# An adaLN transformer layer on 8 cores: constants in one transfer, output banks divided anew between two engines, and an rsqrt placed before a wait

### What does this kernel compute?

```python
mod = (silu(c) @ wmod).reshape(B, 6, 1, -1)
sa, ca, ga, sb, cb, gb = (mod[:, i] for i in range(6))
ga = (2 * (ga >= 0) - 1) * maximum(abs(ga), 0.25)          # and gb likewise
h = layernorm(x) * (1 + ca) + sa
q, k, v = h @ Wq, h @ Wk, h @ Wv                            # 8 heads of 128
ret = (q k^T / sqrt(128) * decay[head]) v                   # causal, decay gamma_h^(n-m)
x = x + ga * ((silu(h @ W_G) * groupnorm(ret)) @ W_O)
h = layernorm(x) * (1 + cb) + sb
hidden = h @ W1 + b1                                        # 1024 -> 4096
q = hidden + (cos(th) * wr + sin(th) * wi) * 0.1 * wi * sin(th + 0.1 * hidden)
x = x + gb * (relu(q) @ W2 + b2)                            # 4096 -> 1024
```

### Which lines change?

- The identity, `c`, the decay column and the four vectors of the feed-forward stage come in one transfer of 128 x 208 words; before they were seven transfers, four of them behind the tables. `ones_f`, before a transfer, is set by POOL.
- The tables `qtab` and `mtab` are issued on SP behind the 16 modulation loads instead of on ACT near the start.
- The columns of `1 + ca` are formed in two halves in two banks, and ACT waits for the first half alone.
- In the feed-forward stage the accumulators 0 and 2 are read by DVE, 1 and 3 by ACT.
- POOL computes the layer norm's rsqrt for tile 1 before it waits for the last output projection and loads the last quarter of W1. The last group norm is applied at step 0 instead of 1.
- At the end, the last three steps of W2 are done accumulator by accumulator, each with its own signal; POOL does the last addition of accumulator 1.

```diff
--- before.py
+++ after.py
@@ -28,16 +28,23 @@
...
-    cst["id_bf"] = np.eye(128, dtype=np.float32).astype(ml_dtypes.bfloat16)
-    cst["ones_f"] = np.ones((128, 128), np.float32)
...
-    cst["gkcol"] = np.stack([GAMMAS[h] ** (128 - n) for h in range(8)], axis=1).astype(np.float32)
...
+def small_pack(c, b1, th, wr, wi):
+
+
+    n = np.arange(128, dtype=np.float64)
+    ident = np.eye(128, dtype=np.float32).astype(ml_dtypes.bfloat16).view(np.float32)
+    gk = np.stack([GAMMAS[h] ** (128 - n) for h in range(8)], axis=1).astype(np.float32)
+    cols = [v.reshape(-1, 128).T for v in (b1, th, wr, wi)]
+    return np.ascontiguousarray(np.concatenate([ident, c.reshape(8, 128).T, gk] + cols, axis=1))
@@ -208,13 +211,15 @@
...
         def sync_program(e):
-            e.dma_start(ccol[:, :], c_h).then_inc(*m.up("c_in", step=16))
+            e.dma_start(pack[:, :], pack_h).then_inc(*m.up("pack_in", step=16))
             for i in range(16):
                 if i >= 6:
                     e.wait_ge(*m.at("acc_sc", i - 6))
                 e.dma_start(wms[i % 6][:, :], wm_h[(i % 8) * 128:(i % 8 + 1) * 128,
                                                    (i // 8) * 1024:(i // 8 + 1) * 1024]
                             ).then_inc(*m.up(f"wms{i % 6}_in", i, 16))
+            for dst, src in [(qtab, "qtab"), (mtab, "mtab")]:
+                e.dma_start(dst[:, :], cst_h[src]).then_inc(*m.up("tab_in", step=16))

@@ -236,7 +241,10 @@
             for tau in range(NG):
                 for j in range(4):
                     i, hf = 2 * tau + j // 2, j % 2
-                    e.wait_ge(*m.at("out_ready" if tau + 1 < NG else "out_last", (tau, j)))
+                    if tau + 1 < NG or j == 1:
+                        e.wait_ge(*m.at("out_ready", (tau, j)))
+                    else:
+                        e.wait_ge(*m.at("out_last", j))
                     e.dma_start(out_h[i * 128:(i + 1) * 128, hf * 512:(hf + 1) * 512],
                                 osb[:, j * 512:(j + 1) * 512]
@@ -327,6 +335,7 @@
                                 W2_h[f * 128:(f + 1) * 128, :]
                                 ).then_inc(*m.up(f"w2q{qt}_in", step=16))

+            e.memset(ones_f[:, :], 1.0)
             e.memset(neghalf[:, :], -0.5).then_inc(*m.up("pool_const"))
             x_in(0)
             x_in(1)
@@ -392,11 +401,12 @@
             gate(15)
             e.wait_ge(*m.at("ret_mm", (15, 1)))
             w2_load(3, range(8))
-            e.wait_ge(*m.at("wo_mm", (15, 1)))
-            w1_load(3, range(8))
             for tau in range(NG):
                 if tau + 1 < NG:
                     ln_rstd("ln2", tau + 1)
+                    if tau == 0:
+                        e.wait_ge(*m.at("wo_mm", (15, 1)))
+                        w1_load(3, range(8))
                 else:
                     for j in range(4):
                         i, hf = 2 * tau + j // 2, j % 2
@@ -404,12 +414,16 @@
                                         xbf[:, i * 1024 + hf * 512:i * 1024 + (hf + 1) * 512],
                                         gbb2[:, hf * 512:(hf + 1) * 512], ALU.add
                                         ).then_inc(*m.up("xb", j))
+                    e.wait_ge(*m.at("xb", 1))
+                    e.wait_ge(*m.at("o_scaled", (tau, 1)))
+                    e.tensor_tensor(osb[:, 512:1024], osb[:, 512:1024], xb[:, 512:1024], ALU.add
+                                    ).then_inc(*m.up("out_ready", (tau, 1)))
                     continue
                 for j in range(4):
                     i, hf = 2 * tau + j // 2, j % 2
                     o = osb[:, j * 512:(j + 1) * 512]
-                    e.wait_ge(*m.at("o_scaled" if j < 2 else "o_copied", (tau, j)))
-                    if j >= 2:
+                    e.wait_ge(*m.at("o_scaled" if j % 2 == 0 else "o_copied", (tau, j)))
+                    if j % 2:
                         step(e.tensor_mul(o, o, gab[:, hf * 512:(hf + 1) * 512]), ("om", tau, j))
                     step(e.tensor_tensor(o, o, gbb2[:, hf * 512:(hf + 1) * 512], ALU.add),
                          ("ob", tau, j))
@@ -537,13 +551,15 @@
                                   start=True, stop=True)
                 mm.then_inc(*m.up(name))

-            e.wait_ge(*m.at("const_in"))
+            e.wait_ge(*m.at("pack_in"))
+            e.wait_ge(*m.at("pool_const"))
             ln_transposes("ln1", 0, 0, trb)
             ln_transposes("ln1", 0, 1, ret0_b)
             e.wait_ge(*m.at("acc_sc", 7))
             columns(acc_sc, score[0], range(0, 8), "sa_cols_mm")
             e.wait_ge(*m.at("acc_sc", 15))
-            columns(acc_sc, score[0], range(8, 16), "sc_cols_mm")
+            columns(acc_sc, score[0], range(8, 12), "ca_low_mm")
+            columns(acc_sc, score[1], range(12, 16), "ca_high_mm")
@@ -619,7 +635,15 @@
                     elif g >= 1:
                         wo(c0 - 2 + (s - 16) // 2, s % 2)

-            for n in range(NSTEP + LAG):
+            def ffn2(k, j):
+                f, t, hf = k % NF, j // 2, j % 2
+                return e.matmul(acc[j][:, :],
+                                actb[:, (k % 4) * 256 + t * 128:(k % 4) * 256 + (t + 1) * 128],
+                                w2q[f // 8][:, (f % 8) * 1024 + hf * 512:
+                                            (f % 8) * 1024 + (hf + 1) * 512],
+                                start=(f == 0), stop=(f == NF - 1))
+
+            for n in range(NSTEP):
                 tau, f = n // NF, n % NF
                 if n < NSTEP:
                     if n == 5:
@@ -646,25 +670,27 @@
                                       h2[tau % 2][:, dk * 256:(dk + 1) * 256],
                                       start=(dk == 0), stop=(dk == 7))
                     mm.then_inc(*m.up("ffn1", n))
-                if n >= LAG:
+                if LAG <= n < NSTEP:
                     k = n - LAG
                     tau, f = k // NF, k % NF
                     if tau == 0 and f % 8 == 0:
                         e.wait_ge(*m.at(f"w2q{f // 8}_in"))
                     e.wait_ge(*m.at("act", k))
                     for j in range(4):
-                        t, hf = j // 2, j % 2
                         if f == 0:
                             if tau == 0:
-                                e.wait_ge(*m.at("retn", (15, hf)))
+                                e.wait_ge(*m.at("retn", (15, j % 2)))
                             else:
-                                e.wait_ge(*m.at("o_scaled" if j < 2 else "o_copied", (tau - 1, j)))
-                        mm = e.matmul(acc[j][:, :],
-                                      actb[:, (k % 4) * 256 + t * 128:(k % 4) * 256 + (t + 1) * 128],
-                                      w2q[f // 8][:, (f % 8) * 1024 + hf * 512:
-                                                  (f % 8) * 1024 + (hf + 1) * 512],
-                                      start=(f == 0), stop=(f == NF - 1))
+                                e.wait_ge(*m.at("o_scaled" if j % 2 == 0 else "o_copied",
+                                                (tau - 1, j)))
+                        mm = ffn2(k, j)
                     mm.then_inc(*m.up("ffn2", k))
+            for j in range(4):
+                for k in range(NSTEP - LAG, NSTEP):
+                    if j == 0:
+                        e.wait_ge(*m.at("act", k))
+                    mm = ffn2(k, j)
+                mm.then_inc(*m.up("ffn2_last", j))
...
         def scalar_program(e):
@@ -674,7 +700,7 @@
                 e.wait_ge(*m.at("tr_mm", (ln, g, r)))
                 if r == 0:
                     if ln == "ln1":
-                        e.wait_ge(*m.at("sc_cols"))
+                        e.wait_ge(*m.at("sc_cols" if g else "ca_low"))
                         if g >= 2:
                             e.wait_ge(*m.at("g_mm", (g - 2, 3)))
@@ -739,16 +765,9 @@
                 e.activation(gatedT[:, (c % 2) * 1024:(c % 2 + 1) * 1024], trb[:, :], AF.Copy
                              ).then_inc(*m.up("gT", c))

-            for dst, src in [(id_bf, "id_bf"), (ones_f, "ones_f")]:
-                e.dma_start(dst[:, :], cst_h[src]).then_inc(*m.up("const_in", step=16))
-            e.wait_ge(*m.at("c_in"))
-            e.activation(silu[:, :], ccol[:, :], AF.Silu).then_inc(*m.up("silu"))
-            for dst, src in [(qtab, "qtab"), (mtab, "mtab"), (gkcol, "gkcol")]:
-                e.dma_start(dst[:, :], cst_h[src]).then_inc(*m.up("tab_in", step=16))
-            for dst, src in [(b1c, b1_h), (qp["th"], th_h), (qp["wr"], wr_h), (qp["wi"], wi_h)]:
-                e.dma_start(dst[:, :], src).then_inc(*m.up("vec_in", step=16))
+            e.wait_ge(*m.at("pack_in"))
+            e.activation(silu[:, :], ccol, AF.Silu).then_inc(*m.up("silu"))
             hT("ln1", 0, 0)
-            e.wait_ge(*m.at("tab_in"))
@@ -811,7 +830,7 @@
                 if n >= LAG + NF - 1 and (n - LAG) % NF == NF - 1 and n - LAG < NSTEP - 1:
                     tau = (n - LAG) // NF
```

(81 more changed lines are left out.)

### What did one profiled run look like?

One profiled execution on the slowest core, in us unless ns is written; L12 is line 12 of the kernel. 1 busy time (PEld: TensorE's weight loads), 2 busy tenths in 40 slices (PEclk: granted clock), 3 DMA queues, 4 the chain that ended last, 5 costly groups with the idle time before them and its releaser, 6 DMA issues.

```text
span 916.1 us, 17753 instructions; the slowest of 8 cores (912.1 to 916.1 us)
## 1 busy us (share of the span) xinstructions
PE 809.8 (88%) x5846; PEld 551.0 (60%) x5936; DVE 543.4 (59%) x1344; ACT 305.7 (33%) x659; POOL 259.6 (28%) x323
## 2 busy tenths in 40 slices
PE   0366766999999999999969999999999999999996
PEld 0353543767576757575646666666666666666663
DVE  3632579779797466656534745647456474564655
ACT  0012414263535153634232242423433324233321
POOL 1202303263555143357220502305023050130610
PEclk9998979899999899999989999999999999999998
DMA  8999764454441026369980100001000010000101
GB/s 225 237 165 171 152 184 123 123 151 112 116 116 24 2 26 107 55 83 167 171 133 2 47 1 14 36 1 48 1 13 35 1 47 1 13 36 1 47 1 47
DMA packets 28169, 69.48 MB, mean 76 GB/s; under 512 B 4016, under 2 KB 4144, under 8 KB 28080
## 3 DMA queue, kind: packets, MB, share of 16 engines
q0 software_dynamic: 13824, 29.37, 20.6%
q1 hardware_dynamic: 12960, 38.28, 13.6%
q10 hardware_dynamic: 1296, 0.69, 0.3%
HBM read 89.30 MB, written 8.39 MB: 107 GB/s over the span
## 4 chain that ended last, share of the span: by engine, by line
PE 78%; DMA 10%; DVE 6%; issue 3%; POOL 1%; ACT 1%; DVEq 0%; SPq 0%; ACTq 0%; POOLq 0%
PE dense L643 24%; PE ret L662 12%; PE score L662 12%; PE dense L447 10%; PE dense L433 9%; PE dense L460 6%; DMA wk_bf<-L_attn_Wk 3%; DMA wms<-L_wmod 3%; DMA wg_bf<-L_attn_W_G 2%; PE trb L472 1%; DVE osb L1084 1%; DVE lnst L834 1%; PE ret L505 1%; PE ret L509 1%; PE score L490 1%
## 5 line engine op out<-in xcount | busy, mean ns | idle before, releaser
L643 PE MATMUL dense<-h,w1q 128*128 128x256 bf16 x2048 | 265.9, 273 | 7.6 <-DVE tb L1065 7.6
L643 PEld LDWEIGHTS dense<-h,w1q 128*128 128x128 bf16 x2048 | 200.1, 98 | 81.7 <-issue 8.1
L809 ACT ACTIVATE sinb<-dense,betac 128x256 bf16<-128x256 f32 x256 | 121.6, 475 | 305.3 <-PE dense L643 294.2
L1065 DVE SCALAR_TENSOR_TENSOR tb<-sinb,acol,dense 128x256 f32<-128x256 bf16 x256 | 122.1, 477 | 167.9 <-ACT sinb L809 167.8
L662 PE MATMUL score<-w2q,actb 128*128 128x512 bf16 x477 | 146.1, 379 | 10.2 <-DVE osb L1084 6.3
L662 PE MATMUL ret<-w2q,actb 128*128 128x512 bf16 x489 | 147.8, 380 | 1.2
L1071 DVE TENSOR_SCALAR actb<-tb,b1c 128x256 bf16<-128x256 f32 x256 | 111.2, 434 | 28.6 <-DVE tb L1065 1.4
L414 POOL TENSOR_TENSOR osb<-osb,gbb 128x512 f32<-128x512 f32 x28 | 35.5, 1266 | 308.3 <-DVE osb L1084 306.3
L662 PEld LDWEIGHTS ret<-w2q,actb 128*128 128x128 bf16 x512 | 50.2, 98 | 59.5 <-issue 0.6
L460 PE MATMUL dense<-wo_bf,gatedT 128*128 128x512 bf16 x248 | 60.6, 387 | 7.6 <-DVE wo_bf L867 7.2
L447 PE MATMUL dense<-wg_bf,h 128*128 128x512 bf16 x248 | 61.4, 387 | 3.9 <-DMA wg_bf<-L_attn_W_G 3.5
(11 more groups left out here) (117 smaller groups left out, 894.1 us busy)
## 6 DMA issues: line engine op xcount, KB each, us to landing
ring<-L_wmod SPq DMA_DIRECT2D x32, 512.0 KB, 5.3
wms<-L_wmod SPq DMA_DIRECT2D x16, 512.0 KB, 10.6
w1q<-L_ffn_W POOLq DMA_DIRECT2D x32, 256.0 KB, 11.2
w2q<-L_ffn_W POOLq DMA_DIRECT2D x32, 256.0 KB, 18.4
OUT<-osb SPq DMA_DIRECT2D x32, 256.0 KB, 2.0
xbf<-L_attn_X POOLq DMA_DIRECT2D x16, 256.0 KB, 8.7
ring<-L_attn_W_O SPq DMA_DIRECT2D x8, 512.0 KB, 5.3
wq_bf<-L_attn_Wq POOLq DMA_DIRECT2D x4, 512.0 KB, 12.2
```

The source lines that it names most:

```text
L643: mm = e.matmul(b[:, 0:256], w1q[f // 8][:, dk * 1024 + (f % 8) * 128: dk * 1024 + (f % 8 + 1) * 128], h2[tau % 2][:, dk * 256:(dk + 1) * ...
L809: e.activation(sinb[:, (n % 4) * 256:(n % 4 + 1) * 256], bank("t", n)[:, 0:256], AF.Sin, bias=betac[:, f:f + 1], scale=0.1).then_inc(*m.up ...
L1065: e.scalar_tensor_tensor(t_, sinb[:, (n % 4) * 256:(n % 4 + 1) * 256], acol[:, f:f + 1], bank("t", n)[:, 0:256], ALU.mult, ALU.add).then_i ...
```

### How long did it take before?

| What | Value |
| --- | --- |
| time, median of 3 runs | 918.77 us (916.15, 918.77, 965.99) |
| profiled execution | 917.64 us, its span 916.1 us |
| busy share of the span | PE 88%, DVE 59%, ACT 33%, POOL 28% |
| chain that ended last, by engine | PE 78%, DMA 10%, DVE 6%, issue 3% |
| mean granted clock of TensorE | 0.973 to 0.978 of full speed over the cores |
| PE idle before its first transposes | 31.6 us |
| PE waits for Wk, Wv, W_G in the first 95 us | 6.0, 6.0, 3.5 us |
| granted clock in 455 to 458, 458 to 466, 466 to 470, 470 to 472 | 1.00, 0.84, 0.50, 0.92 |
| last quarter of W1: issued from 458.8 to 462.4, to landing | 8.4 to 15.9 us |

### Did it help?

New time over old: 0.9903, so faster.

| | Before | After |
| --- | --- | --- |
| time, median | 918.64 us (4 runs) | 908.97 us (4 runs) |
| ratio, 95% interval | 1 | 0.9903 (0.9883 to 0.9922) |
| profiled execution, its span | 917.64 us, 916.1 us | 908.22 us, 906.6 us |
| spans of the eight cores | 912.1 to 916.1 us | 898.5 to 906.6 us |
| mean granted clock of the cores | 0.973 to 0.978 | 0.976 to 0.985 |

The kernel became 1% faster, 9.7 us by the medians, little more than half of the 17.4 us that were forecast. The last two lines are worked out from the first W1 matmul of the slowest core (core 0 before, core 2 after). They say where to look: up to the feed-forward stage the slowest core gained nothing, and behind it 9.6 us.

A forecast was written before the change was run, and what follows sets the result against it. The prediction took TensorE, busy 88% of the span, to bound the kernel past the first 100 us, so only its idle stretches could give time. Terms 9.9 + 1 + 2.1 + 2.9 + 1.5 = 17.4 us gave 901 us, range 895 to 908.

The forecast's parts named there:

- the end: After the last matmuls: finishing bank by bank and moving one addition from DVE to POOL saves 2.9 us.
- the start: Before and during the first weight loads: an earlier modulation saves 1.5 us, though weights bound the stage by the same bytes.
- the group norm: In the feed-forward stage: applying the last group norm one step sooner saves about 1 us.
- the tile boundaries: Seven boundaries in the feed-forward stage: bank 1 goes to ACT, bank 0 still waits; 0.3 us each, 2.1 us.
- The main cause of the gain: Feed-forward entry: an earlier rsqrt on POOL removes 7.6 us of waiting and 2.3 us of slow matmuls, 9.9 us.
- the wait for the last W1 quarter: Feed-forward stage: the fourth quarter, issued no earlier, lands about when wanted, near 478 us; a loss of 0 to 2 us.
- POOL takes one add of 0.7 us: Last additions of the kernel: one moves from DVE's serial work to POOL, 0.7 us of the 2.9 us forecast there.
- 2 us sooner: After the last W2 steps: finishing bank by bank lets DVE start its closing work 2 us earlier.
- less data ahead of the modulation brings it forward by 2 to 3 us: Kernel start: fewer bytes loaded first make the modulation 2 to 3 us earlier, of which 1.5 us was counted as saved.

### Why the prediction came out nearly twice too large

The forecast was 901 us, the sum of five terms worth 17.4 us. What was measured is 0.9903 of before, 9.7 us by the medians, and 909 us lies just above the stated range of 895 to 908. The shortfall is 5.0 us at the end, 1.5 at the start, 0.8 at the group norm and 0.6 at the tile boundaries; the first two are wrong steps, the last two wrong sizes.

**The main cause of the gain: right, and sized right.** At the entry of the feed-forward stage POOL had computed a layer norm's rsqrt only behind a wait for the last output projection and eight loads, so that DVE stopped emptying the dense banks and TensorE stood for 7.6 us and ran at half clock afterwards. Forecast 9.9 us (7.6 of waiting and 2.3 of slow matmuls); the steps concerned became 9.96 us shorter. With this edit alone the kernel took 0.9889 of its time, 10.2 us less: as much as the whole change. Its loads were not issued sooner, and the wait for the last W1 quarter was 0 to 1.6 us, and none on the slowest core.

**The end: wrong sign, the largest miss.** Finishing bank by bank and giving POOL one of DVE's additions was forecast to save 2.9 us; from the last W1 matmul to the end of the span it takes 14.1 us instead of 12.0. The step that failed is "POOL takes one add of 0.7 us": it counted only DVE's time. POOL's last instruction is followed by 7.9 us of DRAIN, which passes SP's wait for the last store by 3.7 us. DVE's own work did become 0.7 us shorter by it, as forecast: its last addition ended 8.0 us behind the last W1 matmul, and 8.7 us with the addition back on DVE. With that addition back on DVE the stretch took 11.1 us and the kernel 0.9863 of before; with a 0.1 us write by POOL put at the end of the old kernel it became 1.0077 times as long. The order by banks alone thus gave 0.9 us and not the "2 us sooner": the first bank's last matmul needs the last activation, for which TensorE waits 0.5 us, so DVE starts 1.3 us sooner, and 0.4 us of that is lost between its instructions.

**The start: 1.5 us forecast, nothing measured.** The forecast itself said that the weights bound this stage by the same bytes, and then took 1.5 us all the same from an earlier modulation. With the start's edits alone the ratio was 1.0009 (0.9990 to 1.0027). The step that failed is that less data ahead of the modulation brings it forward by 2 to 3 us: the first weight loads were issued 4.7 us sooner and ran beside the last modulation loads, and the modulation ended at 43.0 us, 42.8 before (medians over the cores). TensorE's waits for Wk, Wv and W_G, 14.6 us before, were 13.7 us with the start's edits alone and 14.5 us with the whole change (medians again). That the one load took the other's bandwidth was read from the traces, not tested by itself. The Trainium skill (DMA: Bandwidth & Descriptors, Issuing engines are not separate DMA queues) says that transfers started by different engines run on the same 16 DMA engines and interleave; the traces agree in that SP's modulation loads gained nothing while POOL's loads went out sooner.

**Two small terms, mechanism right, size off.** At the seven tile boundaries ACT reads the second bank while DVE reads the first: 0.22 us each, 1.5 us, against 0.3 us and 2.1. The last group norm, applied one step sooner, was to save 1 us and saved 0.2: DVE does it before it empties the first W1 bank instead of after, and the W1 matmuls that wait for that bank stand 1.3 us, which they had not before, while the first W2 matmul no longer waits 2.0 us for the group norm. In the kernel with the rsqrt's edit alone both places cost what they had cost before.

**The core that sets the time, and a gain that is none.** The median of the eight spans fell by 13.9 us, from 914.1 to 900.3, more than the time did. The feed-forward stage gives 9.6 us of it; the rest is that the median core started this stage at 422.5 us instead of 426.8, while the slowest started it at 428.9 and 428.8. That fall is not the change's: with the rsqrt's edit alone and with the write by POOL alone, both with the start as before, the median core starts the stage at 423.4 and 421.8 us, and with the start's edits alone at 426.2. It follows how many cores had a lowered clock near 300 us (last section). Judged by the median core, the start's edits would have looked like a success.

With the measured terms the sum is 10.0 + 0.2 + 1.5 - 2.1 + 0 = 9.6 us, what the slowest core shows (487.3 to 477.7 us).

### What carries over to other kernels?

Look in the program of a helper engine for results that are ready and stand behind a wait that they don't need: here one such order cost 10 us, in the wait and then in the clock. Before work is moved to POOL at the very end, add its closing DRAIN (7.9 us here, from its last instruction) and compare with the landing of the last store; the chain of waits does not show it, the gap between the chain's last piece and the span does. With eight cores, compare the slowest core of one kernel with the slowest of the other, stage by stage, before a gain is credited to an edit: the median core gained 4.3 us here in a stage where the edits gained nothing, and kernels with the old start show the same.

### What did the runs show of the hardware?

**POOL's closing DRAIN.** It ended 7.9 us behind POOL's last instruction after a 128x512 addition of 1.26 us, after a 128x8 write of 0.1 us, and, in the kernels that have neither, after four 128x512 additions long before the end: 7.91 to 7.93 us on all 48 cores of the six profiles. DVE's ended 0.05 us behind its last instruction, ACT's 0.04, and that of TensorE's queue 0.54 us.

**DVE beside POOL.** The addition `osb<-osb,xb` takes DVE 0.69 us, and 1.19 us where POOL's addition of the same form runs beside its first 0.6 us (1.18 or 1.19 us on all eight cores); DVE's multiplication that reads PSUM and one SBUF operand stayed at 0.68 us with 0.5 us of it beside POOL's. The Trainium skill (GPSIMD Engine Reference, Specifications) says that the two engines share SBUF interfaces and contend where a DVE instruction has two SBUF inputs; the trace agrees.

**The same program at a different clock on each core.** The slowest core of after, then another core of the same execution (busy us and counts by engine, granted clock, DMA share, GB/s):

```profile
core 2: us, PE busy (x) PEld busy (x) DVE busy (x) ACT busy (x) POOL busy (x), PEclk, DMA share, GB/s
120.00:140.00 20.00, 10.73 (x48) 5.08 (x47) 12.38 (x17) 2.98 (x9) 1.84 (x2) 0.74 0.56 178
150.00:170.00 20.00, 12.75 (x75) 7.17 (x75) 14.32 (x36) 6.63 (x16) 4.29 (x5) 0.74 0.72 207
290.00:310.00 20.00, 18.91 (x122) 13.64 (x120) 9.68 (x37) 2.78 (x5) 4.54 (x5) 0.83 0.00 1
455.00:475.00 20.00, 19.84 (x143) 13.43 (x145) 8.86 (x22) 8.39 (x18) 4.30 (x8) 1.00 1.02 169
...
core 3: us, PE busy (x) PEld busy (x) DVE busy (x) ACT busy (x) POOL busy (x), PEclk, DMA share, GB/s
120.00:140.00 20.00, 11.32 (x65) 5.86 (x66) 13.77 (x25) 4.39 (x12) 1.84 (x2) 0.83 0.50 162
150.00:170.00 20.00, 13.29 (x91) 8.06 (x92) 14.09 (x38) 4.78 (x9) 5.04 (x5) 0.83 0.55 158
290.00:310.00 20.00, 18.91 (x161) 15.83 (x160) 10.57 (x24) 3.58 (x6) 2.49 (x3) 1.00 0.01 2
455.00:475.00 20.00, 20.00 (x143) 13.55 (x142) 9.52 (x24) 7.43 (x16) 0.00 (x0) 1.00 0.58 92
```

Around 300 us TensorE is equally busy on both (18.91 us); core 2's clock falls to half for a part of it, core 3's does not. (The counts, 122 and 161 matmuls, are not of the same work, since core 3 is 4.7 us ahead when the stretch begins.) From the same Wq matmul to the same matmul of the second modulation core 2 takes 14.15 us and core 3 10.84: the fall costs 3.3 us. The 4.7 us were lost before it: 0.8 us by the start of the second group (105.5 and 104.7 us), the rest behind it, where core 2's granted clock is 0.74 and core 3's 0.83 in both early stretches. Together that is the 8.1 us between their starts of the feed-forward stage (428.9 and 420.8). On both, the 128x1 fp32 matmuls of the second modulation's columns lie between 290 and 310 us. Over the six profiles, 48 cores (worked out from the clock records and the first W1 matmul of each core; starts in us):

```
kernel                      cores with a fallen   their start of the     the others'
                            clock near 300 us     feed-forward stage
before                              6              426.2 to 428.8      424.8 to 424.9
after                               2              427.7 to 428.9      420.8 to 423.2
addition back on DVE                1              428.6               420.3 to 423.9
rsqrt alone                         2              425.1 to 428.4      421.3 to 423.9
start alone                         5              425.5 to 429.0      419.0 to 422.7
write by POOL at the end            1              427.2               419.4 to 423.7
```

Nothing in front of the feed-forward stage differs between the kernels before, with the rsqrt alone and with POOL's write, so the counts 6, 2 and 1 are not the kernels' doing; but one core of eight with the fallen clock is enough to set the time: there was one in every profile, and the slowest core was always one of them. The Trainium skill (TensorE: Matmul & The Clock Gate, The HAM clock gate) says that the gate's count runs freely and does not restart with a kernel, so that one kernel changes clock at different places in different runs; the traces agree in that the same program fell on 6, 2 and 1 of eight cores, and they do not show the reason. What decides it on a given core was not tested.
